# Two of eight slot-blanking writes issued inside the query stage of a one-core MetaFormer layer

### What is the reference?

```python
FQ = high_pass(fuse)                       # |ifft2(masked fft2)|, by a few waves in the kernel
fuse_Query = _conv1x1(FQ, Wq, bq)
Fuse_Q_mask = max over rows of fuse_Query.reshape(H, C * W)
x = x + V + V * mask                       # V = _conv1x1(fuse, Wv, bv)
...
pos = (jnp.cumsum(one_hot, axis=0) * one_hot).sum(-1) - 1
buf = jnp.zeros((E, C, D)).at[idx, pos_safe].set(x, mode='drop')     # unused slots stay zero
ybuf = relu(buf @ w1 + b1) @ w2 + b2
y_tok = ybuf[idx, pos_g] * (prb * kept)                              # dropped tokens stay zero
```

### What was edited?

Of the eight slot writes, numbers 6 and 7 are no longer issued behind the others at the end of the first stage. They are issued in the query stage, after `power` of chunks 2 and 4, on the same queue and with the same data. The count of writes and the waits for them are unchanged.

```diff
             unrolled(NCH, 2, [(1, x_offset), (1, x_part), (1, blank_rows)])
-            for q in range(3, ROWS // P // BLANK):
+            for q in range(3, ROWS // P // BLANK - 2):
                 blank_slots(q)
...
-            unrolled(NCH, 2, [(0, power), (0, blank_tokens)])
+            def last_blanks(k, m, over):
+                if k in (2, 4):
+                    blank_slots(ROWS // P // BLANK - 2 + k // 4)
+
+            unrolled(NCH, 2, [(0, power), (0, blank_tokens), (0, last_blanks)])
```

### Where does the old version spend its time?

The page is one execution under the profiler, slowest core; times in us unless marked ns, Lnnn a source line. Parts: engine busy times, 40 slices in busy tenths (PEclk is TensorE's granted clock), DMA queues, the critical chain, the costliest instruction groups (busy, mean ns, idle before and its releaser), DMA issues.

```text
span 945.2 us, 14241 instructions
## 1 busy us (share of the span) xinstructions
PE 839.8 (89%) x5042; PEld 560.4 (59%) x5042; DVE 698.8 (74%) x1577; ACT 607.3 (64%) x926; POOL 271.3 (29%) x294
## 2 busy tenths in 40 slices
PE   5564769999999997999999999999999999999374
PEld 4454638888999985555555555555555555554163
DVE  5997858998899982577777776777777777755453
ACT  5887946643444552687776876877867768766133
POOL 3335046640665562011221211111222211111300
PEclk9986969999999998999999999999999999999766
DMA  6459965500232115223033051230240521000199
GB/s 191 135 174 229 238 169 197 184 5 6 104 126 73 67 58 160 55 87 102 1 96 93 17 159 43 88 105 4 88 114 27 148 60 43 7 1 21 60 381 359
DMA packets 58543, 101.04 MB, mean 107 GB/s; under 512 B 6422, under 2 KB 37194, under 8 KB 58344
## 3 DMA queue, kind: packets, MB, share of 16 engines
q1 hardware_dynamic: 38936, 50.91, 18.3%
q0 software_dynamic: 13664, 38.93, 14.2%
q10 hardware_dynamic: 5872, 10.29, 2.8%
HBM read 51.76 MB, written 53.47 MB: 111 GB/s over the span
## 4 chain that ended last, share of the span: by engine, by line
PE 75%; DVE 6%; DMA 5%; issue 3%; ACT 2%; POOL 1%; ACTq 0%; POOLq 0%; SPq 0%; DVEq 0%
PE banks L1379 25%; PE banks L1396 25%; PE banks L1319 6%; DMA out_dram<-planar 3%; PE banks L1258 3%; PE banks L1311 3%; PE banks L1193 2%; PE banks L1409 2%; PE banks L1363 2%; PE banks L1185 2%; DVE hi L867 2%; PE banks L1250 1%; DVE m L874 1%; ACT planar L714 1%; PE banks L1320 1%
## 5 line engine op out<-in xcount | busy, mean ns | idle before, releaser
L1396 PE MATMUL banks<-h_hl,w_hl 128*128 128x480 f16 x1152 | 264.2, 366 | 0.5 <-DVE y L1108 0.5
L1379 PE MATMUL banks<-x_hl,w_hl 128*128 128x480 f16 x1152 | 264.4, 366 | 0.0
L500 POOL DMA_INDIRECT token_y<-y_rows,number x96 | 107.2, 1117 | 422.9 <-DVE y_rows L1126 404.2
L1099 DVE TENSOR_TENSOR h_hl<-h,h_hl 128x480 f16<-128x480 f32 x192 | 125.7, 655 | 131.5 <-ACT h L654 127.6
L653 ACT ACTIVATE h_hl<-banks,b_here,units 128x480 f16<-128x480 f32 x192 | 143.9, 749 | 121.2 <-PE banks L1379 119.0
L1396 PEld LDWEIGHTS banks<-h_hl,w_hl 128*128 128x128 f16 x1152 | 112.6, 98 | 121.4 <-issue 1.5
L1379 PEld LDWEIGHTS banks<-x_hl,w_hl 128*128 128x128 f16 x1152 | 112.6, 98 | 105.4 <-DVE x_hl L1085 0.2
L654 ACT ACTIVATE h<-banks,b_here,units 128x480 f32<-128x480 f32 x192 | 142.8, 744 | 0.0
L489 POOL DMA_INDIRECT slot_rows<-ut,slot x56 | 58.5, 1045 | 71.1 <-DVE slot L990 57.7
L1319 PE MATMUL banks<-wv,fc 128*128 128x256 f32 x288 | 73.0, 385 | 0.0
L1185 PE MATMUL banks<-ident,work 128*128 128x128 f32 x288 | 44.5, 306 | 21.4 <-DMA work<-in_x 8.3
(11 more groups left out here) (164 smaller groups left out, 1423.0 us busy)
## 6 DMA issues: line engine op xcount, KB each, us to landing
w_raw<-in_w SPq DMA_DIRECT2D x16, 1024.0 KB, 6.4
slot_rows<-ut POOLq DMA_DIRECT2D x8, 1590.0 KB, 24.6
rows<-slot_rows SPq DMA_DIRECT2D x24, 496.9 KB, 6.9
work<-in_x SPq DMA_DIRECT2D x18, 512.0 KB, 3.8
token_y<-ut POOLq DMA_DIRECT2D x6, 1536.0 KB, 7.2
y_in<-token_y SPq DMA_DIRECT2D x18, 512.0 KB, 11.9
out_dram<-planar ACTq DMA_DIRECT2D x18, 512.0 KB, 6.7
ut<-in_inv SPq DMA_DIRECT2D x18, 96.0 KB, 2.5
```

What stands on the lines that cost most here:

```text
L500: pool.indirect_dma_start(out=token_y[:, :], out_offset=bass.IndirectOffsetOnAxis(number[m % PAIR][:, j:j + 1], 0), in_=y_rows[m % 2][:, j ...
L1099: dve.tensor_tensor(part[:, 1, :], h32[f % 2][:, :], part[:, 0, :], ALU.subtract).then_inc(h_lo, 1)
L1379: last = pe.matmul(o, w1_hl[b][:, wp, u, f * P:(f + 1) * P], x_hl[m % 2][:, xp, u, :], start=n == 0, stop=n == 5)
L1396: last = pe.matmul(banks[:, 3 + u, 0:STEP], w2_hl[b][:, wp, f, u * P:(u + 1) * P], part[:, hp, :], start=f == 0 and wp + hp == 0, stop=f = ...
```

### What were the times without the change?

| | |
|---|---|
| time, median of 3 runs (lowest to highest) | 947.35 us (945.46 to 947.56) |
| the profiled execution's own time, and its span | 946.99 us, 945.2 us |
| TensorE, VectorE, ScalarE, GpSimd busy share of the span | 89%, 74%, 64%, 29% |
| share of TensorE and of VectorE in the chain that ended last | 75%, 6% |
| one slot write (`slot_rows<-ut`), median from issue to landing | 1590.0 KB, 24.6 us |
| one token write (`token_y<-ut`), median from issue to landing | 1536.0 KB, 7.2 us |
| one basis load (`ut<-in_inv`), median from issue to landing | 96.0 KB, 2.5 us |
| first and last issue of the eight slot writes | 71.5 us, 84.4 us |

### What was expected?

TensorE was taken to set the pace in the query stage's first half, one chunk every 4.17 us. Gain 0 to 0.3 us and cost 0 to 0.2 us cancelled within 0.3 us: 947.3 us, range 945.3 to 949.5 us.

### What happened to the run time?

Run time went up by 0.76%.

| | before | with the change |
|---|---|---|
| time, median (lowest to highest), 6 runs each | 946.28 us (943.52 to 947.56) | 953.1 us (951.69 to 954.46) |
| span of the profiled execution | 945.2 us | 952.7 us |
| GpSimd, start of the power sum of chunk 17 | 202.21 us | 209.41 us |

The ratio is 1.0076, with an interval of 1.0057 to 1.0095: the kernel is slower by 6.8 us at the medians, outside the predicted range. The start of the last power sum moved by 7.2 us and the span by 7.5 us, so the loss lies inside the query stage.

The account below looks back on a forecast made before the run.

Parts of the forecast that it names:

- the added cost: In the query stage, two slot-write issues on GpSimd, about 1.04 us each, mostly fit its idle times: 0 to 0.2 us.
- the sum: Gain of 0 to 0.3 us against cost of 0 to 0.2 us: zero within 0.3 us, so 947.3 us.
- the two writes fill the gaps between token writes: In the query stage, token writes come 8.3 us apart; the queue catches up long before the gate waits for the blanks.
- Late basis loads: In the query stage, fuller DMA engines make three or four loads late by about 1 us each: 951 us; slower overall 0.20.
- What is taken away ahead of the stage: Two of eight slot writes leave the backlog, which ends some 13 us earlier, near 114 us; gain 0 to 0.3 us.

### Why the prediction of no change was wrong

- **The main cause.** GpSimd's token write (one that blanks `token_y`; a slot write blanks `slot_rows`) behind the power sum of chunk 5 was held for 11.14 us. A write covers 12 rows for each of 128 partitions, 1536 row pieces. This one is the eleventh on GpSimd's queue; it brings the row pieces written there past 15,360, and it was held until the last write in flight had landed. Before the change it is the same write, but the one ahead had landed at 149.4 us and it went out at 152.01 us without waiting. The change put a slot write into flight at 146.75 us that landed at 161.9 us. GpSimd's power sums feed ScalarE, VectorE and TensorE, so the stage ended 7.2 us later. Giving three early slot writes to SyncE's queue, with the writes in the stage unchanged, removed the hold, and the ratio to the kernel before went from 1.0076 to 1.0014. Putting the eleventh write directly behind the tenth in the kernel before made a hold of 6.35 us and 5.4 us of time by the medians (4.2 us by the spans), with no slot write in the stage at all. So the hold makes some 4 to 5.5 us of the 6.8 us, and the denser traffic the rest.
- **The step that failed.** The prediction priced the added cost at 0 to 0.2 us: two issues on GpSimd of 1.04 us each, against idle times of 1.22 and 1.96 us. The two issues did fit. But the sum had no term for the issues behind them, which it left at their old cost whatever is in flight, and one of these cost 11.14 us of idle time. That the eight slot writes before the stage had gone out without a hold, with up to seven in flight, says nothing of later writes: what counts is where the issue falls in the queue's sequence, and what is in flight there.
- **That the two writes fill the gaps between token writes, 8.3 us apart, and the queue catches up before the gate.** The queue did catch up long before the end of the stage, but the gaps were too small. Before the change one token write, with the basis loads beside it, already kept the DMA engines busy for about 5 of the 8.3 us (length, busy time of each engine, granted clock, DMA share, GB/s):

```profile
136.00:138.00 2.00, 1.82 (x8) 1.85 (x9) 1.97 (x3) 1.94 (x2) 1.80 (x1) 0.50 0.98 342
138.00:140.00 2.00, 2.00 (x12) 2.00 (x11) 1.96 (x1) 1.06 (x1) 0.88 (x1) 0.50 1.00 326
140.00:142.00 2.00, 2.00 (x13) 1.96 (x13) 0.00 (x0) 0.00 (x0) 1.90 (x1) 0.65 0.45 168
```

  A slot write is larger still (1590 against 1536 KB), so the pair does not fit. With the change the DMA share stayed at 0.95 or above in every stretch of 2 us from 136 to 158 us, and that is what the held write met.
- **Late basis loads, the way to slower that was named, with 951 us.** Real, but the smaller part. A load had 7.3 us; the longest took 9.2 us with the change and 9.7 us with the hold taken out by way of SyncE's queue. TensorE waited 1.77 us once and 3.9 us in two waits, respectively. With the hold taken out the two added writes cost 1.3 us by the medians against a control that has them ahead of the stage, and the profiled stage was 3.0 us longer than before the change and 4.2 us longer than the control's. The loss was larger in another kernel without the hold, which had only three slot writes ahead and three late in the stage: 951.95 us, with 5.6 us of such waits, 2.7 us of them behind the late writes. Its profiled execution was its fastest, 3.2 us over before in the span, and where the other 2 us of its median lie is not settled.
- **What is taken away ahead of the stage gains nothing.** Right. The DMA engines ran empty at about 114 us as forecast, and the first power sum started at 128.79 us instead of 128.81 us.
- **The range.** It was set mostly by the spread of the runs before, 2.1 us, and its upper end of 949.5 us left out even the 951 us of the late basis loads; the chance of slower was 0.20. The hold was outside the sum altogether.

Of the mechanism, the runs show the position by the amount written (in rows or bytes, which no run separates), the wait for all that is in flight and the release 0.4 to 0.5 us after the last landing. That GpSimd's descriptors lie in a buffer of fixed length, whose end they reach there, would explain all three, but it was only argued. The Trainium skill, in "DMA: Bandwidth & Descriptors", section "Terms", says that for a DMA issued from GpSimd software writes the descriptors (the records that tell a DMA engine what to move) to rings in SBUF, and that for the hardware path they are fed to the engines directly. The runs agree in so far as the profile lists GpSimd's queue as software_dynamic and SyncE's as hardware_dynamic. The three slot writes given to SyncE took the first from 38.93 to 34.05 MB, and they no longer counted toward the hold: the token write of chunk 5 went out at once, though as much had been written ahead of it by both queues together. No run looked at the buffer itself.

### What carries over to other kernels?

A DMA issue on GpSimd is not a fixed 1.0 to 1.3 us: at one point in its sequence it waited 6.35 to 11.14 us for every earlier write in flight, and in a stage where GpSimd computes, that delays the stage. Before moving large writes into such a stage, find in the trace what is in flight at each later issue, and keep the queue drained at the held one or put bulk writes on another engine's queue. And an "issue" idle of many microseconds on GpSimd ahead of a DMA is to be compared with the landing of the write before it.

### What did the runs show of the hardware that was not expected?

- The hold follows the amount written and not the count of writes: six writes issued as three of twice the size left it at the same place, 10.28 us long against 11.14 us. With all slot writes ahead of the stage, the twelfth write directly behind the eleventh was not held at all (946.63 us).
- It is not a matter of depth: up to seven slot writes of 1590 KB were in flight together ahead of the stage without a hold (the first had landed 2.9 us before the last was issued), and one token write in flight sufficed for it inside, where the eleventh was put directly behind the tenth. The release followed the landing of the last write in flight by 0.4 us with the change, 0.4 us with six slot writes made three, and 0.5 us with that one token write.
- With the change, the granted TensorE clock fell twice inside the stage from 2.4 to 1.2 GHz, which is 0.50 in the profile. Its mean was 0.59 and 0.55 in the two stretches from 152 to 156 us, after TensorE had been busy for 2.2 of the 4 us before, with a wait of 1.77 us for a basis load. It was 0.50 from 170 to 172 us, after TensorE had been busy for 2.6 of the 6 us from 164 us, while the chain of the held power sums caught up:

```profile
152.00:154.00 2.00, 2.00 (x13) 2.00 (x13) 0.92 (x1) 1.97 (x3) 0.00 (x0) 0.59 1.08 377
154.00:156.00 2.00, 2.00 (x12) 2.00 (x12) 0.00 (x0) 0.91 (x1) 0.00 (x0) 0.55 1.01 222
...
170.00:172.00 2.00, 2.00 (x10) 2.00 (x11) 2.00 (x2) 1.41 (x2) 2.00 (x1) 0.50 1.01 350
```

Before the change the clock stayed at 1.00 from 142 to 200 us. What the two falls cost by themselves was not measured.
